# A two-layer model on one core: the end of a batch in layer 0 is put in another order

### What is the reference?

```
xn = layernorm(x)
q, k, v = split(xn @ qkv_w + qkv_b)          # 16 heads of 16, each token sees the 128 before it
rq = xn @ rq_w;  rk, rv = split(mean of every 8 tokens of xn @ rkv_w)   # 4 latent heads
local  = softmax(q k^T / 4, masked) v;   remote = softmax(rq rk^T / 4, masked) rv @ rout_w
gate   = sigmoid(local @ gl_w + remote @ gr_w)
s = (gate*local + (1-gate)*remote) @ out_w
g = layernorm(gelu(xn @ W_fc^T)) @ W_proj^T   # 1024 hidden values
x = x + s * silu(g)
```

### Which lines change?

Nothing is computed otherwise. What each engine's list has in another place or form:

- PE, feed-forward: a block's hidden values are turned round before the block ahead of it is contracted; the turn of the next batch's `xn` (`head_turn`) stands before the last contraction.
- PE, end of the batch: after q and k come three blocks of v, the turn of `xn2`, the fourth block, the logits, the latent products, which now go to `psT`, the first two units' scores (`head_scores`), and then the counts. All of `idle_work` is gone (20 matmuls in a batch).
- ACT: the copy of `xnT` ahead of the silu, the second piece of `qX` ahead of `xn2T`.
- DVE: the values `vv` and the token numbers before the wait for `esc`; `hot` in one instruction; the maxima of unit 0 (`scored_first`) right behind it, then the sum of the marks straight to bf16, then the maxima of unit 1.
- DVE: what made `slot` out of the counts (`route`) is cut into five parts, which stand in units 0 to 4 of the next batch, each behind that unit's `maxima`. After the last batch they follow the loop.
- POOL's scatter waits for a `slot` that comes with unit 4. Before the first batch the lists of marks are filled so that nothing is written.

```diff
-                        pool.wait_ge(slot_ok.sem, slot_ok.value(b, 0))
+                        pool.wait_ge(slot_ok.sem, slot_ok.value(b, 1))
...
-                        ins = a.activation(rqX[:, h, :], psS[:, 0, :], ACT.Identity, bias=rqbias[:, h:h + 1],
+                        ins = a.activation(rqX[:, h, :], psT[:, 0:S], ACT.Identity, bias=rqbias[:, h:h + 1],
...
+                        head_turn(b)
                         wait(ff_ok, NBLK)
                         silu_ok.raised_by(a.activation(ff[:, :, :], ff[:, :, :], ACT.Silu))
                         head_qk(b)
+                        head_q(b, 1, 4)
...
-                        head_q(b, 1, 4)
...
+                def head_pool(b, half):
+
+                    if half == 1:
+                        dve.wait_ge(headchain.sem, in_head(b, headchain, 2))
+                        raise_head(b, pooled_ok, v.tensor_scalar(pooled[:, :, :], pooled[:, :, :], 1.0 / CH, None, ALU.mult))
+                        return
...
+                def scored_first(b, u):
+
+                    dve.wait_ge(s_ok.sem, ahead(b, s_ok, u + 1))
+                    raise_head(b, max_ok, v.tensor_reduce(nmax[:, u % 2, :], scored(u), axis=AX.X, op=ALU.max, negate=True))
+                    dve.wait_ge(max_ok.sem, ahead(b, max_ok, u + 1))
...
+                def route(b, step, link):
+
+                    if step == 0:
+                        dve.wait_ge(count_ok.sem, count_ok.value(b, 0))
+                        link(v.tensor_tensor(pos[:, :, :], cnt[:, 0:NBLK, :],
+                                             taken[:, :].unsqueeze(1).to_broadcast([P, NBLK, E]), ALU.add))
+                        link(v.tensor_tensor(taken[:, :], cnt[:, NBLK, :], taken[:, :], ALU.add))
+                        link(v.tensor_tensor(dense[:, :, :], sel_h[:, :, :], sc[:, :, :], ALU.mult))
+                    if step == 1:
+                        link(v.tensor_reduce(gsum[:, :], dense[:, :, :], axis=AX.X, op=ALU.add))
+                        link(v.tensor_scalar(gsum[:, :], gsum[:, :], 1e-12, None, ALU.max))
+                        link(v.reciprocal(gsum[:, :], gsum[:, :]))
+                        link(v.tensor_tensor(over[:, :, :], pos[:, :, :],
+                                             limit[:, :].unsqueeze(1).to_broadcast([P, NBLK, E]), ALU.is_ge))
+                    if step == 2:
+                        link(v.tensor_tensor(xn2[:, :, D:D + E], dense[:, :, :],
+                                             gsum[:, :].unsqueeze(2).to_broadcast([P, NBLK, E]), ALU.mult))
+                        link(v.scalar_tensor_tensor(pos[:, :, :], over[:, :, :], FAR, pos[:, :, :], ALU.mult, ALU.add))
+                    if step == 3:
+                        link(v.tensor_tensor(tmp[:, :, :, :], hot[:, :, :, :],
+                                             pos[:, :, :].unsqueeze(2).to_broadcast([P, NBLK, TOPK, E]), ALU.mult))
+                    if step == 4:
+                        link(v.tensor_reduce(slotf[:, :, :], tmp[:, :, :, :], axis=AX.X, op=ALU.add))
+                        slot_ok.raised_by(v.tensor_copy(slot[:, :, :], slotf[:, :, :]))
+                        dve.wait_ge(slot_ok.sem, slot_ok.value(b, 1))
...
-                        maxima(0)
-                        maxima(1)
                         for u in range(NU):
...
-                            elif u + 2 < NU:
+                            else:
                                 maxima(u + 2)
+                                route(b, u, link)
...
                         tell(stats(x1, link), var2_ok)
+                        head_pool(b, 0)
                         wait(rstd2_ok, 2)
                         tell(normalize(xn2[:, :, 0:D], x1), xn2_ok)
-                        head_pool(b)
-
+                        head_pool(b, 1)
+                        head_values(b)
+                        link(v.tensor_scalar(token[:, :], token[:, :], float(S), None, ALU.add))
+                        link(v.tensor_copy(xn2[:, :, D + E:ROW].bitcast(U32), token[:, :].unsqueeze(2)))
...
-                        for j in range(NBLK):
-                            link(v.tensor_tensor(hot[:, j, :, :], iota_e[:, :].unsqueeze(1).to_broadcast([P, TOPK, E]),
-                                                 topf[:, j, :].unsqueeze(2).to_broadcast([P, TOPK, E]), ALU.is_equal))
-                        link(v.tensor_reduce(sel[:, :, :], hot[:, :, :, :].rearrange("p j k e -> p j e k"),
-                                             axis=AX.X, op=ALU.add))
-                        tell(v.tensor_copy(sel_h[:, :, :], sel[:, :, :]), sel_ok)
-                        head_values(b)
...
+                        link(v.tensor_tensor(hot[:, :, :, :].rearrange("p j k e -> p (j k) e"),
+                                             iota_e[:, :].unsqueeze(1).to_broadcast([P, NBLK * TOPK, E]),
+                                             topf[:, :, :].rearrange("p j k -> p (j k)").unsqueeze(2).to_broadcast([P, NBLK * TOPK, E]),
+                                             ALU.is_equal))
+                        scored_first(b, 0)
+                        with nc.allow_low_precision(reason="whole numbers up to 4"):
+                            tell(v.tensor_reduce(sel_h[:, :, :], hot[:, :, :, :].rearrange("p j k e -> p j e k"),
+                                                 axis=AX.X, op=ALU.add), sel_ok)
+                        scored_first(b, 1)
...
-                    if b is not None:
-                        idle_work(psS[:, 3, :], 4)
+
+                def head_qk(b):
...
-                    pe.wait_ge(proj_v.sem, in_head(b, proj_v, 1))
-                    raise_head(b, proj, through(psS[:, 0, :], lambda k: wrq[:, k, :], lambda k: xnT[:, k, :]))
-                    pe.wait_ge(proj_v.sem, in_head(b, proj_v, 2))
+                    raise_head(b, proj, through(psT[:, 0:S], lambda k: wrq[:, k, :], lambda k: xnT[:, k, :]))
...
+                def head_scores(b, u):
+
+                    pe.wait_ge(proj_a.sem, in_head(b, proj_a, 4))
+                    pe.wait_ge(proj_v.sem, in_head(b, proj_v, 2 * u + 2))
+                    raise_head(b, s_ok, product(u))
...
-                        idle_work(po[:, 0, :], 5)
                         wait(proj_v, 0)
                         wait(proj_a, 0)
-                        scores(0)
-                        scores(1)
-                        idle_work(po[:, 0, :], 5)
...
-                        wait(ht_ok, NBLK)
+                        turn_hidden(0)
+                        for j in range(NBLK):
+                            if j + 2 < NBLK:
+                                expand(j + 2)
+                            if j + 1 < NBLK:
+                                turn_hidden(j + 1)
+                            else:
+                                wait(ht_ok, NBLK)
+                                head_turn(b)
+                            contract(j)
...
                         head_qk(b)
+                        head_v(b, range(3))
                         wait(xn2_ok, 1)
                         xn2T_tr.raised_by(flip(xn2))
+                        head_v(b, (3,))
                         wait(ff_ok, NBLK)
-                        idle_work(po[:, 1, :], 3)
                         wait(xn2T_ok, 1)
                         for j in range(NBLK):
                             ins = through(po[:, 0, j * E:(j + 1) * E], lambda k: xn2T[:, k, j * P:(j + 1) * P],
                                           lambda k: gate_w[:, k, :])
                         logit_ok.raised_by(ins)
-                        head_v(b)
-                        idle_work(po[:, 1, :], 3)
+                        head_latent(b)
+                        head_scores(b, 0)
+                        head_scores(b, 1)
+
                         wait(sel_ok, 1)
```

More of the change, by code:

```diff
@@ L872, in _ @@
+                for step in range(4):
+                    route(B, step, last)
+                last(v.tensor_reduce(slotf[:, :, :], tmp[:, :, :, :], axis=AX.X, op=ALU.add))
+                v.tensor_copy(slot[:, :, :], slotf[:, :, :]).then_inc(slot_ok.sem, 1)
                 for s in (var_ok, xn_ok, pooled_ok, proj_v, max_ok, cv_ok, loc_done, lat_done, gate_in, mix_ok, post_cp,
@@ L908, in head_qk, with head_v @@
                                                     lambda k: xnT[:, k, :]))
-                def head_v(b):
-                    for j in range(NBLK):
+                def head_v(b, blocks):
+                    for j in blocks:
                         pe.wait_ge(proj_a.sem, in_head(b, proj_a, 1 + j))
@@ L1073, in _, with turn_hidden @@
                         wait(post_cp, 4 * NBLK)
[L1074 removed]
+                        def turn_hidden(j):
                             wait(gelu_ok, j + 1)
```

138 lines of the change are left out of this document (62 added, 76 removed).

### What does the profiler show before the change?

How to read it: one execution, slowest core, us unless ns; L and a number is a source line. 1 busy time by engine, 2 the same in 40 slices (tenths; PEclk the granted TensorE clock), 3 DMA queues, 4 the chain that set the end, 5 groups by cost and what they waited for, 6 DMA issues and landing times. The chain is left out here.

```text
span 6447.5 us, 90556 instructions
## 1 busy us (share of the span) xinstructions
PE 5322.0 (83%) x28264; PEld 3486.5 (54%) x28264; DVE 5000.3 (78%) x5675; ACT 3604.7 (56%) x6846; POOL 3971.0 (62%) x2172
## 2 busy tenths in 40 slices
PE   6998899888888967788887888877878878878876
PEld 4565565555655544455555555555555545545553
DVE  4555656655556545999998999998999999999984
ACT  3444444444444434766666666676666666666651
POOL 1111111111111125999999999999999999999970
PEclk9999999999999988889888888988888988978987
DMA  2000000000000013423323324233233242242337
GB/s 109 30 24 24 30 18 18 18 18 18 18 22 30 18 40 126 138 85 111 112 90 122 96 87 132 89 104 113 89 115 108 82 135 88 81 137 85 100 116 265
DMA packets 276762, 522.38 MB, mean 81 GB/s; under 512 B 69386, under 2 KB 165008, under 8 KB 274994
## 3 DMA queue, kind: packets, MB, share of 16 engines
q1 hardware_dynamic: 241650, 493.06, 23.7%
q0 software_dynamic: 22560, 10.09, 0.8%
q10 hardware_dynamic: 12064, 13.17, 0.6%
HBM read 444.73 MB, written 107.19 MB: 86 GB/s over the span
## 5 line engine op out<-in xcount | busy, mean ns | idle before, releaser
L1844 POOL TENSOR_TENSOR m_dBu<-m_u,m_BC 128x1024 f32<-128x1024 f32 x1024 | 2504.0, 2579 | 6.8 <-issue 3.8
L1606 PE MATMUL m_psY<-m_ident,m_hC 128*128 128x128 f32 x8192 | 1213.4, 306 | 489.9 <-DVE m_hC L1994 444.3
L1976 DVE TENSOR_TENSOR_SCAN m_psH<-m_psH,m_dBu 128x1024 f32<-128x1024 f32 x640 | 1461.1, 2283 | 92.9 <-ACT m_psH L1747 68.7
L1606 PEld LDWEIGHTS m_psY<-m_ident,m_hC 128*128 128x128 f32 x8192 | 1079.5, 159 | 738.8 <-DVE m_hC L1994 556.3
L1834 POOL TENSOR_TENSOR m_hC<-m_hh,m_BC 128x1024 f32<-128x1024 f32 x384 | 982.0, 2557 | 128.1 <-DVE m_hh L1976 128.1
L1515 PE MATMUL m_psP<-m_xT,m_wi 128*128 128x512 f32 x2112 | 993.6, 616 | 71.9 <-DMA m_wi<-m_BC 60.8
L489 POOL DMA_INDIRECT expert_rows<-sb_xn,sb_slot x272 | 266.4, 979 | 1047.0 <-DVE sb_nmax L709 709.0
L1976 DVE TENSOR_TENSOR_SCAN m_hh<-m_psH,m_dBu 128x1024 f32<-128x1024 f32 x384 | 875.3, 2279 | 7.5 <-DVE m_dt L1895 3.5
L1745 ACT ACTIVATE m_psH<-m_dt,m_al 128x512 f32<-128x512 f32 x1024 | 696.9, 681 | 257.6 <-DVE m_hh L1976 246.5
L1994 DVE TENSOR_TENSOR m_hC<-m_psH,m_BC 128x1024 f32<-128x1024 f32 x640 | 782.5, 1223 | 61.7 <-PE m_psY L1606 1.0
L1747 ACT ACTIVATE m_psH<-m_dt,m_al 128x511 f32<-128x511 f32 x1024 | 689.7, 674 | 0.0
(11 more groups left out here) (278 smaller groups left out, 8321.3 us busy)
## 6 DMA issues: line engine op xcount, KB each, us to landing
m_BC<-mixer_inputs SPq DMA_DIRECT2D x264, 1024.0 KB, 6.9
m_wi<-conv_weights SPq DMA_DIRECT2D x128, 512.0 KB, 3.3
expert_rows<-sb_empty SPq DMA_DIRECT2D x8, 1156.0 KB, 14.6
sb_xa<-x SPq DMA_DIRECT2D x17, 512.0 KB, 6.5
m_xT<-xn_feature_major SPq DMA_DIRECT2D x17, 512.0 KB, 4.9
m_wz<-f_win SPq DMA_DIRECT2D x17, 512.0 KB, 4.2
mixed_rows<-m_yo SPq DMA_DIRECT2D x17, 512.0 KB, 9.9
sb_xr<-x SPq DMA_DIRECT2D x16, 512.0 KB, 5.8
```

What stands on the lines that cost most here:

```text
L1606: ins = t.matmul(psY[:, i * P:(i + 1) * P], hC[:, v % NC, k, i * P:(i + 1) * P], ident[:, :], start=False, stop=(j == SUM_ORDER[-1] and k ...
L1844: dBu_ok.raised_by(g.tensor_tensor(dBu[:, w % NB, :, :], u[:, m % 2, :].unsqueeze(1).to_broadcast([P, 2, S]), BC[:, j, 0, :, :], ALU.mult))
L1976: scan_ok.raised_by(v.tensor_tensor_scan(both(h), both(psH[:, w % 2, :, :]), both(dBu[:, w % NB, :, :]), 0.0, ALU.mult, ALU.add))
```

### How fast was the old version?

| | |
|---|---|
| median of 3 runs | 6436.9 us (6435.01 to 6436.98) |
| the profiled execution | 6449.54 us, its span 6447.5 us |
| layer 0, 16 batches | to about 2400 us |
| PE busy, share of the span | 5322.0 us, 83% |
| DVE busy | 5000.3 us, 78% |
| ACT busy | 3604.7 us, 56% |
| POOL busy | 3971.0 us, 62% |

### Faster or slower?

New time over old: 0.972, so faster.

The changed kernel takes 6256.3 us in the median of 3 runs (6253.15 to 6258.34), 0.972 of the time before, 95% interval 0.9698 to 0.9742. Forecast were 6281, with a range of 6238 to 6338. The profiled execution took 6258.34 us with a span of 6256.2; PE is busy 5226.2 us of it (84%), DVE 4963.8 (79%), ACT 3603.1 (58%), POOL 3975.9 (64%).

A forecast was written before the change was run, and what follows sets the result against it. Two strands at each batch's end, the result's and the projections', both ending at about 945 us, were taken as the bound. 8.7 + 1.7 - 0.3 = 10.1 us for 15 ends is 151, together 155: 6281 us, range 6238 to 6338.

The forecast's parts named there:

- The turn of unit 0: End of the batch: unit 0 turned 20.7 us behind the last contraction instead of 29.4, a gain of 8.7 us.
- The second strand: Projections at the batch's end: latent products, ACT's scaling and scores fit with 0.45 and 0.15 us to spare.
- `xn2`'s turn and ACT's `qX`: End of the batch: turn at most 0.2 us late, nothing charged; second `qX` done at +9.9, slack 1.0 us.
- Feed-forward: Last contractions: two PE waits hidden, turn of `xn` moved ahead; the last contraction ends 1.7 us earlier per batch.
- The five parts: Making of `slot` in units 0 to 4: mostly hidden, costing 0.3 us a batch, bounds 0 and 4.2.
- Idle work at nothing: PE's idle work at the end of the batch: its removal priced at nothing.
- from C to the turn: Stretch from the last contraction's end to unit 0's first turn; expected sign there: granted clock 1.00.
- The loop's stall: PE's 3.6 us where the loop turns back, now fully on the path; extra 0.8 us, three times, left out.
- The rival of a fall at the end of the batch: Clock falls at the batch's end for a stretch or two: 51 us more, 6332; chance 0.09.
- The mean over batches: All batches of layer 0: 10.1 us less each; falls' share left as in the mean interval of 142.8 us.
- Start and layer 1: Outside the 15 ends: start at nothing, first feed-forward stage 1.7 us less, last end perhaps 2 us less.
- the forecast's own range: Whole kernel: the as-forecast case, 6281 us, 6255 to 6310 by the terms' bounds; chance 0.74.

The follow-up runs named there:

- 6: Changed kernel with the sum of the marks on DVE ahead of the maxima of unit 0: 6273.3 us.
- 2: Changed kernel with PE's old order at the end of the batch, marks' sum again ahead of unit 0's maxima, `slot` still put off: 6391.7 us.
- 8: Changed kernel with the latent products in the scores' buffer again: 6277.7 us.
- 1: Kernel before with the new feed-forward order alone: 6403.6 us.
- 3: Changed kernel with the making of `slot` in one piece ahead of unit 0's copy: 6308.6 us.
- 11: Changed kernel with DVE again waiting behind each of its maxima for these maxima themselves: 6272.7 us.
- 5: Kernel before with all of its idle work taken out, nothing else: 6435.3 us.
- 7: Changed kernel with idle matmuls at the end of the batch, three ahead of the logits and five ahead of the counts: 6262.0 us.
- 12: Kernel before with DVE's wait behind the maxima of units 2 to 19 asking for two less, so always met: 6427.0 us.
- 4: Changed kernel with seven idle matmuls on PE behind the turn of unit 18: 6214.6 us.
- 9: Kernel of 4 with eight more idle matmuls (four, two, two) ahead of the last steps before the feed-forward stage: 6211.3 us.
- 10: Kernel of 9 with eight batches instead of four in a turn of layer 0's loop: 6198.3 us.

### Why was the prediction right?

- **The turn of unit 0, 8.7 us.** 8.77 measured, each step within 0.2: `hot` at +17.68, the maxima at +18.50, the turn at +20.67 behind the counts, which wait 1.17 us for the marks. The second strand came as worked out: scores from +16.70, `rvv` done at +18.87, forecast +16.6 and +18.9. 6 shows that the order of maxima and marks is worth what was worked out, 2 and 8 that the second strand had to move as well, by its place and by its buffer.
- **`xn2`'s turn and ACT's `qX`.** PE waited 0.18 us for DVE instead of coming 0.2 late; `qX` ended 0.06 us behind the start of that turn, and `xn2T` wasn't delayed.
- **Feed-forward, 1.7.** 1.81, and 1.82 alone in 1.
- **The five parts, 0.3.** 0.35, whole 5.4 to 5.9 (3). But with the wait as it was before, the parts cost 0.55 (11: 13.10 for units 0 to 4, and 12.55 before): that 0.35 is so near is in part luck, since the wait that I had not seen gave 0.2 back.
- **Idle work at nothing.** Right in its sum (5, 7), and the granted clock was 1.00 from C to the turn except where the loop turns back. But 5 shows the reason to be incomplete: in the old order the idle work did hold the clock at that place; it is the new order that makes it needless there.
- **The loop's stall, left as it is.** The mechanism stands: 3.45 us ahead of unit 0. But the clock falls at its end, 6.8 us in three of three turns. The rival of a fall at the end of the batch came true there alone; the intervals with a turn are 6.3 us above those with the same other falls (138.6 and 132.3). Before, such an interval was 4.0 above (143.47 and 139.46), so a turn became 2.3 us dearer and not 0.8, 7 us in three that the forecast left out.
- **The mean over batches.** 10.1 were forecast; 11.06 came in batches with the same falls, 0.83 of it by the wait of 11 and 12, which the diff shows and I had not seen. That gain was no part of the forecast. The mean interval fell by 10.74: the falls behind the 15 starts add up to about 167 us after and 156 before.
- **Start and layer 1.** The first L868 is 6.7 us earlier, 1.7 were forecast. In the kernel before the clock is at 0.50 for 10.2 us ahead of it, in the changed one for 3.4; but in 4 and 11, with no such fall there, it starts at 195.8 and 200.4, so the falls explain the difference in part at most. Behind the last L868 the time is 4074.2 us and was 4097.7. Of these 23 I had forecast 2, and they came: the last `slot` is made 23.3 us behind L868 where it was 25.3, and layer 1 begins 2.0 us earlier. The other 21 lie in layer 1, whose code is the same. In the other kernels here that part lies between 4069.5 (6) and 4103.6 (5), so I take them for its scatter and not for the change's doing. That isn't shown: the four profiles with the old end of the batch have 4091.9 to 4103.6, the ten with the new one, or most of it, 4069.5 to 4091.4.

The profiled execution became 191 us shorter, 155 were forecast: 10 of the 36 lie in the 15 intervals, 5 at the start, 21 in layer 1. So the mechanism of layer 0 was right to the few tenths of a batch above, and that the total lies at the lower edge of the forecast's own range, 6255 to 6310, is for the most part due to what no step of it had.

### What carries over to other kernels?

Where two strands end at the same time, follow both to their end before pricing the move of one: with DVE's work put off but PE's old order the change gave 12 us beside the feed-forward order, with both 148. Cut an interval of both kernels at the same marks and compare batches with the same falls of the clock, before the mean over all. A wait whose count has shifted is an edit too: look for every counter that a moved instruction raises.

### What did the runs show of the hardware?

- The clock fell to 0.50 behind a stretch in which PE was busy for 1.58 of 3.40 us and its longest wait was 1.82 us, and seven matmuls that nobody reads, 1.67 us of PE's time, brought 42 us.
- Falls come back at other places when an edit moves the work: 5 took idle work away, got falls at the end of the batch and lost others later, with no difference in the time.
- A turn of the loop, 3.45 to 3.83 us in which PE had nothing to issue, cost 5.3 to 5.9 us with the fall of the clock at its end; eight batches in a turn took 13 us off (9 and 10).
- What lies behind the last L868, the unchanged layer 1 above all, takes 4069 to 4104 us; the mean granted clock behind the last L868 is 0.869 to 0.870 in the two profiles of 4069.5 and 4074.2 and 0.862 to 0.867 in the others. Why it differs stays open.
- A wait for an instruction's own end costs DVE 0.12 us (1.26 and 1.14 us from the start of the maxima to the next start, 11 and 12).
